# Fourier layer of a fused operator and token kernel: one matmul of 384 columns for all twelve ky of an image, and intermediate results kept contiguous in k

## The chip, the cores and the metric

The kernel runs on one core of a Trainium2 chip. The metric is the device time of one execution in microseconds (us), as the median of several runs. Engines are named as in the profile: PE is TensorE with its matmuls, PEld its weight loads, DVE is VectorE, ACT is ScalarE, POOL is GpSimd, SP is SyncE, which issues the transfers.

## The reference

Sixty-four images of 64 x 64 pixels with 3 channels go through a Fourier neural operator: a linear map to 32 channels, a layer norm, four layers, and a small perceptron that gives one value for each pixel. The rows of pixels are then joined with 77 text tokens and pass through global attention, a mixture of experts, head attention and a second set of experts. The change touches only the four operator layers:

```
x_ft = rfft2(x)
out_ft[:, :, :12, :12]  = einsum('bixy,ioxy->boxy', x_ft[:, :, :12, :12],  w1)
out_ft[:, :, -12:, :12] = einsum('bixy,ioxy->boxy', x_ft[:, :, -12:, :12], w2)
x1 = irfft2(out_ft)
h = gelu(layer_norm(x1 + conv(x)))      (no gelu in the last layer)
```

So each channel image is taken to 24 x 12 modes (24 kx along h, 12 ky along w), the channels are mixed mode by mode with complex weights, and the result is taken back.

## The kernel before, in words

**Tiling.** The 64 images are done in four octets of 16. An octet is four tiles of four images (TILE_IMG = 4), 128 partitions = 4 images x 32 channels, and 4096 pixels in the free dimension. Two tiles form a pair (PAIR = 2), and the two pairs are called sides. Each octet runs a first norm and four layers (a hardware loop, index `it` from 0 to 15 over the whole program), then the perceptron. Everything is fp32 around the change. All engines run lists written out by hand, with semaphores between them.

**One layer, up to the mixing of channels** (`layer_step` on PE and DVE):
1. DVE transposes Z in blocks of 32 x 32 into ZW (`turn`, L633, 8 pieces of 2048 elements, four of them after the norm has ended), so that w stands on the partitions.
2. PE transforms along w (`along_w`, L405, 32 x 32 tiles, 512 columns = 32 h x 16 channels, accumulated over the two halves v of w). A call is for a side and for a group of 16 channels. A result has (k, real or imaginary) on the partitions, 24 of 32 used, and (h, channel) in the columns.
3. DVE transposes that back out of PSUM (`keep_u`, L687, 16 pieces of 512 elements a layer: i = 0 to 3 are side 0 group 0, 4 to 7 side 0 group 1, 8 to 11 side 1 group 0, 12 to 15 side 1 group 1). It reads PSUM with a step of 16 elements (h inside, channel outside), and writes k inside. `U[side]` holds them in ZW with a step of 64 elements (256 bytes) between neighbours in k and with the channels side by side. The first four pieces stand inside `norm` on DVE, at its end (L648), ahead of the last four turns.
4. PE transforms along h (`along_h`, L423, two row halves of 64 partitions x 128, 192 columns = 6 ky x 32 channels). Its result has kx (and real, imaginary) on the partitions. `BANKS` gives four banks of PSUM to each half.
5. DVE transposes the result (`kept`, L701, 16 pieces of 384 elements a layer), so that the channels stand on the partitions, into MB. Reads of PSUM are contiguous, and writes are runs of 32 contiguous elements.
6. PE mixes the channels (L463, 144 matmuls of 32 columns a layer, in two parts of 6 ky each). Part 0 waits for `v_kept` 6 of 8, part 1 for all 8.

**Order.** PE may start `along_w(1, group, 0)` when the third pair of turns is done, and `along_w(1, 1, 0)` when all eight pieces of side 0 are out of PSUM (`u_kept` 4 x (group + 1), L440). `along_h` takes the banks that `keep_u` of side 1 has left (L413), and on side 1 the banks that L701 has left (L415). In the trace each fp32 matmul stands as two records.

The layout of the intermediate results is set by two lines ahead of the engines' lists:

```
U = [lane[:, 128 * o:128 * o + 128, 0:32].rearrange("p (i k) c -> p i c k", k=32) for o in range(SIDES)]
MB = lane[:, 0:MODES * OCT, 32:64].rearrange("p (k b) x -> p k b x", b=OCT)
```

`lane` is ZW seen as 256 rows of 64 elements in each partition. SR holds ten rows of 512 elements, the squares (SQ, the first five) and reciprocal roots (RS) of the norm; its first six also hold YT[1] later in the layer.

Of the kernel before, what the change touches and what calls it, by code (L numbers as in the profile page):

```python
# [16 lines left out]
BATCH, SIDE, CH = 64, 64, 32  # L17
LAYERS, MODES = 4, 12
PIX = SIDE * SIDE
OCT = 16  # L20
TILE_IMG = P // CH
TILES = OCT // TILE_IMG
PAIR = 2
SIDES = TILES // PAIR
# [4 lines left out]
KRI = 2 * MODES  # L29
# [191 lines left out]
def operator(nc, din, hid, prm, tab, fc0c, fc1g, n_oct=N_OCT):  # L221

    t = lambda name: tab[:, TABLE_AT[name][0]:sum(TABLE_AT[name])]
    q = lambda name, rows=P: prm[0:rows, PRM[name][0]:sum(PRM[name])]
    tok = hid.rearrange("(b s) d -> b (s d)", s=SEQ)
    with ExitStack() as ctx:
# [7 lines left out]
        SR = sb("SR", [P, 2 * YB, CHUNK])  # L234
        SQ, RS = SR[:, 0:YB, :], SR[:, YB:2 * YB, :]
        HALF_KY = MODES // 2
# [2 lines left out]

        zw = ZW[:, :, :].rearrange("p t n -> p (t n)")  # L240
        lane = zw.rearrange("p (r l) -> p r l", l=64)
        U = [lane[:, 128 * o:128 * o + 128, 0:32].rearrange("p (i k) c -> p i c k", k=32) for o in range(SIDES)]
        MB = lane[:, 0:MODES * OCT, 32:64].rearrange("p (k b) x -> p k b x", b=OCT)
        Y = [a.rearrange("p (y b) x -> p y b x", b=OCT) for a in (lane[:, 0:96, 0:32], lane[:, 96:192, 32:64])]
        YT = [YT0[:, :, :, :], SR[:, 0:6, :].rearrange("p a n -> p (a n)").rearrange("p (y b x) -> p y b x", b=OCT, x=32)]
# [10 lines left out]
        PS = ctx.enter_context(nc.psum_tensor("PS", [P, 8, CHUNK], F32))  # L256
# [10 lines left out]
        NCH = TILES * CHUNKS  # L267
# [40 lines left out]
        BANKS = ((2, 3, 4, 7), (0, 1, 5, 6))  # L308
# [65 lines left out]
        def _(pe):  # L374
# [21 lines left out]
            def layer_step(it, n):  # L396
# [10 lines left out]
                                mm.then_inc(u_mm, 1)  # L407

                def along_h(side, half):
                    for img in range(TILE_IMG):  # L410
                        if img % 2 == 0:
                            if side == 0:
                                pe.wait_ge(u_kept, it * 16 + 8 + 4 * half + img + 2)  # L413
                            else:
                                pe.wait_ge(v_kept, it * 8 + 2 * half + img // 2 + 1)  # L415
                            pe.sem_inc(passed, 1)
                        for ri in range(2):
                            for g in range(PAIR):
                                rows = slice(SIDE * g, SIDE * g + SIDE)
                                bank, at = BANKS[half][2 * (img // 2) + g], HALF_KY * CH * (img % 2)  # L420
                                k0 = 2 * HALF_KY * half + ri
                                frm = U[side][rows, img, :, k0:k0 + 2 * HALF_KY - 1:2].rearrange("p c k -> p k c")
                                mm = pe.matmul(PS[:, bank, at:at + HALF_KY * CH], t(f"fh{ri}")[rows, :], frm, start=(ri == 0), stop=(ri == 1))  # L423
                        if img % 2 == 1:
                            mm.then_inc(v_mm, 1)


                pe.wait_ge(turned, it * HALVES + 4)
# [21 lines left out]

                pe.wait_ge(weights_signed, it + 1)
                for part in range(2):
                    pe.wait_ge(v_kept, it * 8 + 2 * part + 6)
                    pe.sem_inc(passed, 1)
                    for y in range(HALF_KY):
                        for x in range(HALF_KX):
                            for odd in range(2):
                                ky, kx = HALF_KY * part + y, 2 * x + odd
                                to = slice(64 * odd, 64 * odd + 64)
                                bank, at = MIX_BANKS[part][y // 2], 2 * OCT * (HALF_KX * (y % 2) + x)  # L460
                                result = PS[to, bank, at:at + 2 * OCT].rearrange("p (s b) -> p s b", b=OCT)
                                images = MB[:, ky, :, kx:kx + 17:16].rearrange("p b s -> p s b")
                                mm = pe.matmul(result, WS[:, MODES * ky + kx, :], images, start=True, stop=True)  # L463
                    mm.then_inc(mix_mm, 1)

                for unit, (half, g) in enumerate(T_UNITS):
# [9 lines left out]
                    for y in range(HALF_KY):  # L476
                        at = CHUNK * T_SLOTS[unit % 4] + P * y
                        mm = pe.matmul(psf[:, at:at + P], YT[half][:, y, TILE_IMG * g:TILE_IMG * (g + 1), :], t("ih"), start=True, stop=True)
# [9 lines left out]
                for u in range(TILES * N_HBLK // 4):  # L488
# [6 lines left out]
                    g = u // 4  # L495
# [129 lines left out]
        def _(dve):  # L625
            def norm(n, it=None):
# [8 lines left out]
                for c in range(NCH + 1):  # L635
# [7 lines left out]
                    if c >= 1:  # L643
# [2 lines left out]
                        z = pixels(ZT, v)  # L646
                        dve.scalar_tensor_tensor(out=z, in0=of_bank(SQ[:, v % YB, :]), scalar=1.5, in1=z, op0=ALU.subtract, op1=ALU.mult).then_inc(norm_done, 1)  # L647
                    if c == NCH and it is not None:  # L648
                        for i in range(4):
                            keep_u(it, i)  # L650
                    for k in range(HALVES):
# [37 lines left out]
            def layer_step(it, n, layer, last):  # L689
# [2 lines left out]
                for i in range(4, 16):  # L692
                    keep_u(it, i)
                for side in range(SIDES):
                    for half in range(2):
                        for pair in range(TILE_IMG // 2):
                            dve.wait_ge(v_mm, it * 8 + 4 * side + 2 * half + pair + 1)
                            for g in range(PAIR):
                                frm = PS[:, BANKS[half][2 * pair + g], 0:2 * HALF_KY * CH].rearrange("p (b k c) -> p b k c", b=2, c=CH)
                                b0 = TILE_IMG * (PAIR * side + g) + 2 * pair  # L700
                                kept = dve.transpose(MB[:, HALF_KY * half:HALF_KY * (half + 1), b0:b0 + 2, :].rearrange("p k b x -> p b k x"), frm)  # L701
                            kept.then_inc(v_kept, 1)

                for part in range(2):
                    dve.wait_ge(mix_mm, it * 2 + part + 2)
# [3 lines left out]
                    for side in range(SIDES):  # L709
                        b = slice(8 * side, 8 * side + 8)  # L710
# [1107 lines left out]
```

## Time and profile before

| what | value |
|---|---|
| median of 3 runs | 5884.48 us (5876.71 to 5885.25) |
| the profiled execution's own time | 5900.01 us |
| its span in the profile | 5898.2 us |
| mean granted TensorE clock | 0.924 of full |
| PE busy | 4890.0 us (83%), 48958 records |
| PEld busy | 2897.4 us (49%) |
| DVE busy | 3429.5 us (58%) |
| ACT busy | 3497.3 us (59%) |
| POOL busy | 137.0 us (2%) |

Busy is the time in which an engine executes something; the shares are averages over stages with different limits. The operator takes the first 60% of the span or so and the token stages the rest. In groups of instructions a row gives the busy time together and the mean duration of one instruction; in the timeline neighbouring instructions of a kind are merged into one row.

### The profile page before, as it was taken

How to read it: one execution, taken by the hardware profiler on the slowest of the kernel's cores; microseconds unless marked ns; L12 is line 12 of the kernel's file. 1: busy time of each engine (PE TensorE's matmuls, PEld its weight loads, DVE VectorE, ACT ScalarE, POOL GpSimd, SP SyncE). 2: the span in 40 equal slices, each digit the busy share in tenths (PEclk: the TensorE clock that was granted, in tenths of full speed). 3: DMA queues.
4: the chain of work that ended last, by engine and by line, in shares of the span. 5: the costliest groups of instructions: out<-in, count | busy, mean ns of one | idle time of the engine just before them, and what ended most of it. 6: DMA issues, size and time to landing. Idle time of an engine off the chain costs nothing. (4 is left out here: it accounts for less than half of the span.)

```text
span 5898.2 us, 120639 instructions
## 1 busy us (share of the span) xinstructions
PE 4890.0 (83%) x48958; PEld 2897.4 (49%) x48958; DVE 3429.5 (58%) x4681; ACT 3497.3 (59%) x5936; POOL 137.0 (2%) x21
## 2 busy tenths in 40 slices
PE   1888898888897898897898894999999993687686
PEld 0577762677752677752777741333333332265322
DVE  7877759777759777769777765000000005567555
ACT  1656667555677555578555574666666662354343
POOL 0000000000000000000000000000000000000000
PEclk9899899898998998998999997999999996899899
DMA  2000010000010000010000011000000000030000
GB/s 104 33 33 33 1 58 35 33 33 33 1 58 35 33 34 33 1 58 35 33 33 33 1 59 38 1 1 1 2 1 1 1 1 1 3 33 4 1 1 16
DMA packets 46366, 140.96 MB, mean 24 GB/s; under 512 B 38032, under 2 KB 40272, under 8 KB 41040
## 3 DMA queue, kind: packets, MB, share of 16 engines
q1 hardware_dynamic: 45840, 133.08, 6.3%
q8 instruction: 436, 7.14, 0.5%
q14 instruction: 90, 0.74, 0.0%
HBM read 127.36 MB, written 6.98 MB: 23 GB/s over the span
## 5 line engine op out<-in xcount | busy, mean ns | idle before, releaser
L1082 ACT ACTIVATE E<-att_ps 128x512 f32<-128x512 f32 x1278 | 750.3, 593 | 383.7 <-PE att_ps L1033 383.5
L513 PE MATMUL PS<-Z,conv_now 128*128 128x128 f32 x4096 | 805.2, 278 | 13.4 <-DVE Z L638 13.4
L387 PE MATMUL PS<-SR,tab 128*128 128x512 f32 x1280 | 701.6, 635 | 125.9 <-ACT SR L575 96.9
L514 PE MATMUL PS<-tab,ZW 96*128 96x128 f32 x4096 | 803.7, 278 | 0.0
L513 PEld LDWEIGHTS PS<-Z,conv_now 128*128 128x128 f32 x4096 | 666.6, 194 | 253.1 <-issue 217.7
L1033 PE MATMUL att_ps<-queries,XP 64*64 64x512 f32 x5112 | 732.5, 600 | 34.6 <-issue 32.2
L1045 PE MATMUL att_ps<-E,XB 64*64 64x512 f32 x5112 | 728.4, 608 | 18.6 <-ACT E L1082 12.0
L638 DVE SCALAR_TENSOR_TENSOR Z<-PS,vecs_now,SR 128x512 f32<-128x512 f32 x640 | 478.4, 747 | 411.7 <-ACT SR L579 411.7
L514 PEld LDWEIGHTS PS<-tab,ZW 96*128 96x128 f32 x4096 | 632.6, 194 | 0.0
L575 ACT ACTIVATE SR<-PS,vecs_now 128x512 f32<-128x512 f32 x640 | 435.6, 682 | 214.9 <-PE PS L514 191.7
L1097 DVE COPY sums_feature<-att_ps 128x512 f32<-128x512 f32 x18 | 12.4, 691 | 940.0 <-PE att_ps L1045 940.0
L579 ACT ACTIVATE SR<-PS,epsb 128x512 f32<-128x512 f32 x640 | 437.3, 683 | 78.5 <-PE PS L387 78.1
L581 ACT ACTIVATE SR<-SR,epsb 128x512 f32<-128x512 f32 x640 | 462.1, 722 | 20.8
L647 DVE SCALAR_TENSOR_TENSOR Z<-SR,Z 128x512 f32<-128x512 f32 x640 | 454.3, 712 | 0.0
L641 DVE SCALAR_TENSOR_TENSOR SR<-PS,SR 128x512 f32<-128x512 f32 x640 | 440.6, 688 | 1.4
L1033 PEld LDWEIGHTS att_ps<-queries,XP 64*64 64x64 f32 x5112 | 252.4, 135 | 346.2 <-issue 330.0
L1045 PEld LDWEIGHTS att_ps<-E,XB 64*64 64x64 f32 x5112 | 175.8, 133 | 444.9 <-issue 439.8
L405 PE MATMUL PS<-ZW,tab 32*32 32x512 f32 x4096 | 216.1, 880 | 199.9 <-DVE ZW L633 135.6
L323 ACT COPY ZW<-PS 128x384 f32<-128x384 f32 x64 | 51.5, 929 | 514.3 <-PE PS L463 514.3
L387 PEld LDWEIGHTS PS<-SR,tab 128*128 128x128 f32 x1280 | 209.3, 200 | 199.2 <-ACT SR L575 171.3
L633 DVE STREAM_TRANSPOSE ZW<-Z 128x2048 f32<-128x2048 f32 x128 | 283.6, 2271 | 28.2 <-ACT Z L567 28.2
L608 ACT ACTIVATE SR<-PS,prm 128x1024 f32<-128x1024 f32 x256 | 271.2, 1111 | 20.4 <-PE PS L529 20.4
(251 smaller groups left out, 6923.2 us busy)
## 6 DMA issues: line engine op xcount, KB each, us to landing
WS<-in_spec SPq DMA_DIRECT2D x16, 4608.0 KB, 14.6
ZW<-in_pix SPq DMA_DIRECT2D x20, 2048.0 KB, 15.3
tpr<-in_tokprm SPq DMA_DIRECT2D x1, 2939.0 KB, 9.5
att<-XP SPq DMA_DIRECT2D x9, 256.0 KB, 3.9
mha_v<-att SPq DMA_DIRECT2D x8, 288.0 KB, 8.6
result<-H SPq DMA_DIRECT2D x1, 2240.0 KB, 12.0
hid<-in_txt SPq DMA_DIRECT2D x4, 308.0 KB, 3.9
hid<-Z SPq DMA_DIRECT2D x64, 16.0 KB
```

Source lines behind the costliest of these rows:

```text
L387: pe.matmul(PS[:, YB + v % VB, :], t("mean"), SQ[:, v % YB, :], start=True, stop=True).then_inc(var_done, 1)
L513: pe.matmul(block, conv[:, :], pixels(ZT, c)[:, HBLK * k:HBLK * k + HBLK, :], start=True, stop=False)
L514: mm = pe.matmul(block, TT[0:HBLK * KRI, g, 4 * j + k, :], table, start=False, stop=True)
L575: act.activation(SQ[:, c % YB, :], PS[:, c % YB, :], ACT.Square, bias=vecs[:, 0:1]).then_inc(sq_done, 1)
L579: act.activation(RS[:, v % YB, :], PS[:, YB + v % VB, :], ACT.Abs_reciprocal_sqrt, bias=epsb[:, 0:1]).then_inc(root_done, 1)
L581: act.activation(SQ[:, v % YB, :], RS[:, v % YB, :], ACT.Square, bias=epsb[:, 1:2], scale=0.5 ** 0.5).then_inc(half_square_done, 1)
L638: dve.scalar_tensor_tensor(out=pixels(ZT, c), in0=of_bank(PS[:, c % YB, :]), scalar=vecs[:, 0:1], in1=of_bank(RS[:, c % YB, :]), op0=ALU.a ...
L641: dve.scalar_tensor_tensor(out=SQ[:, c % YB, :], in0=PS[:, YB + c % VB, :], scalar=LN_EPS, in1=SQ[:, c % YB, :], op0=ALU.add, op1=ALU.mult ...
L647: dve.scalar_tensor_tensor(out=z, in0=of_bank(SQ[:, v % YB, :]), scalar=1.5, in1=z, op0=ALU.subtract, op1=ALU.mult).then_inc(norm_done, 1)
L1033: mm = pe.matmul(ps[H2 * side:H2 * side + H2, j % 4, :], XF[r:r + H2, at:at + H2], Q[r:r + H2, half, :], start=True, stop=True)
L1045: mm = pe.matmul(ps[to:to + H2, 4 + 2 * half + r, :], X[rows, j, :], E[rows, j % 4, :], start=(p == 0), stop=(j >= NJ - 2))
L1082: act.activation(E[:, j % 4, :], ps[:, j % 4, :], ACT.Exp, accum_out=SUM[:, j, bass.ds(n, 1)]).then_inc(weighed, 1)
```

## The change

Four things are done.

- `along_h` takes all 12 ky of an image in one matmul of 384 columns, channel outside and ky inside, where it took 6 ky of an image in 192 columns. The moving operand is now read with every second element of U (real or imaginary part), contiguous otherwise. There are half as many matmuls, and each fills 384 columns of one bank. A call of `along_h` is for two images, not for a half of the ky of four.
- `U` is contiguous in k. Side 0 lies in SR (its first eight rows), side 1 in the lanes of ZW with k inside and one channel for each row of 64.
- The transposes of the result (L701 before) are for one image with its 12 ky. They read PSUM with a step of 12 elements, and write runs of 32 as before. Sixteen pieces of 384 elements a layer remain.
- Two waits: both parts of the mixing wait for all of `v_kept` (8), and DVE waits for its own last `norm_done` ahead of the first four `keep_u`, since they now write into SR, which the end of the norm reads.

```
-        U = [lane[:, 128 * o:128 * o + 128, 0:32].rearrange("p (i k) c -> p i c k", k=32) for o in range(SIDES)]
+        U = [SR[:, 0:8, :].rearrange("p a n -> p (a n)").rearrange("p (i c k) -> p i c k", c=CH, k=32),
+             lane[:, 0:128, 0:32].rearrange("p (i c) k -> p i c k", c=CH)]
...
                 def along_h(side, half):
-                    for img in range(TILE_IMG):
-                        if img % 2 == 0:
-                            if side == 0:
-                                pe.wait_ge(u_kept, it * 16 + 8 + 4 * half + img + 2)
-                            else:
-                                pe.wait_ge(v_kept, it * 8 + 2 * half + img // 2 + 1)
-                            pe.sem_inc(passed, 1)
+                    for img in (2 * half, 2 * half + 1):
+                        if side == 0:
+                            pe.wait_ge(u_kept, it * 16 + 8 + 4 * half + 2 * (img % 2) + 2)
+                        else:
+                            pe.wait_ge(v_kept, it * 8 + img + 1)
+                        pe.sem_inc(passed, 1)
                         for ri in range(2):
                             for g in range(PAIR):
                                 rows = slice(SIDE * g, SIDE * g + SIDE)
-                                bank, at = BANKS[half][2 * (img // 2) + g], HALF_KY * CH * (img % 2)
-                                k0 = 2 * HALF_KY * half + ri
-                                frm = U[side][rows, img, :, k0:k0 + 2 * HALF_KY - 1:2].rearrange("p c k -> p k c")
-                                mm = pe.matmul(PS[:, bank, at:at + HALF_KY * CH], t(f"fh{ri}")[rows, :], frm, start=(ri == 0), stop=(ri == 1))
-                        if img % 2 == 1:
-                            mm.then_inc(v_mm, 1)
+                                frm = U[side][rows, img, :, ri:ri + KRI - 1:2]
+                                mm = pe.matmul(PS[:, BANKS[half][2 * (img % 2) + g], 0:MODES * CH], t(f"fh{ri}")[rows, :], frm, start=(ri == 0), stop=(ri == 1))
+                        mm.then_inc(v_mm, 1)
...
-                    pe.wait_ge(v_kept, it * 8 + 2 * part + 6)
+                    pe.wait_ge(v_kept, it * 8 + 8)
...
                     if c == NCH and it is not None:
+                        dve.wait_ge(norm_done, (n + 1) * NCH)
                         for i in range(4):
                             keep_u(it, i)
...
                 for side in range(SIDES):
-                    for half in range(2):
-                        for pair in range(TILE_IMG // 2):
-                            dve.wait_ge(v_mm, it * 8 + 4 * side + 2 * half + pair + 1)
-                            for g in range(PAIR):
-                                frm = PS[:, BANKS[half][2 * pair + g], 0:2 * HALF_KY * CH].rearrange("p (b k c) -> p b k c", b=2, c=CH)
-                                b0 = TILE_IMG * (PAIR * side + g) + 2 * pair
-                                kept = dve.transpose(MB[:, HALF_KY * half:HALF_KY * (half + 1), b0:b0 + 2, :].rearrange("p k b x -> p b k x"), frm)
-                            kept.then_inc(v_kept, 1)
+                    for img in range(TILE_IMG):
+                        dve.wait_ge(v_mm, it * 8 + 4 * side + img + 1)
+                        for g in range(PAIR):
+                            frm = PS[:, BANKS[img // 2][2 * (img % 2) + g], 0:MODES * CH].rearrange("p (c k) -> p k c", c=CH)
+                            kept = dve.transpose(MB[:, :, TILE_IMG * (PAIR * side + g) + img, :], frm)
+                        kept.then_inc(v_kept, 1)
```

On DVE, at the end of a norm, the list of the kernel before reads (PS is PSUM, the numbers behind a row are partitions and the shape of the free dimension):

```order
L647 SCALAR_TENSOR_TENSOR Z<-SR,Z 128x16x32 [waits corrected] x2
L685 ISA
L687 STREAM_TRANSPOSE ZW<-PS 128x16x32 [waits u_mm]
L687 STREAM_TRANSPOSE ZW<-PS 128x16x32 x3
L630 REGISTER_ALU
```

and that of the changed kernel:

```order
L644 SCALAR_TENSOR_TENSOR Z<-SR,Z 128x16x32 [waits corrected] x2
L646 ISA
L683 ISA [waits norm_done]
L685 STREAM_TRANSPOSE SR<-PS 128x512 [waits u_mm]
L685 STREAM_TRANSPOSE SR<-PS 128x512 x3
```

The order of the four transposes is the same; the wait for `norm_done` has come in ahead of them, and they write to SR as one contiguous run, not to ZW in two dimensions.

On PE, at the end of `along_h` and the beginning of the mixing, the list before is

```order
L415 REGISTER_ALU
L423 MATMUL PS<-ZW,tab 128x192 [waits v_kept]
L423 MATMUL PS<-ZW,tab 128x192 x7
L423 MATMUL PS<-ZW,tab 128x192 [waits v_kept]
L423 MATMUL PS<-ZW,tab 128x192 x7
L451 REGISTER_ALU
L463 MATMUL PS<-ZW,WS 64x32 [waits weights_signed,v_kept]
L463 MATMUL PS<-ZW,WS 64x32 x71
```

and now

```order
L415 REGISTER_ALU
L421 MATMUL PS<-ZW,tab 128x384 [waits v_kept]
L421 MATMUL PS<-ZW,tab 128x384 x3
L421 MATMUL PS<-ZW,tab 128x384 [waits v_kept]
L421 MATMUL PS<-ZW,tab 128x384 x3
L448 REGISTER_ALU
L460 MATMUL PS<-ZW,WS 64x32 [waits weights_signed,v_kept]
L460 MATMUL PS<-ZW,WS 64x32 x71
```

The waits stand at the same places, with four matmuls of 384 columns behind each where there were eight of 192. The wait ahead of the mixing reads alike and now asks for the last piece.

## Rows read from the trace of the kernel before

**Rows 1.** Page, span and busy time of each engine.
```profile
span 5898.2 us, 120639 instructions
...
PE 4890.0 (83%) x48958; PEld 2897.4 (49%) x48958; DVE 3429.5 (58%) x4681; ACT 3497.3 (59%) x5936; POOL 137.0 (2%) x21
```

**Rows 2.** Timeline of PE in one layer: start us, us, instructions, [idle before <-releaser].
```profile
199.65 2.34 PE L405 MATMUL PS<-ZW,tab 32*32 32x512 f32 x64 [1.37 <-DVE SR L641]
208.76 2.02 PE L405 MATMUL PS<-ZW,tab 32*32 32x512 f32 x32 [6.78 <-DVE ZW L633]
213.15 2.02 PE L405 MATMUL PS<-ZW,tab 32*32 32x512 f32 x32 [2.37 <-DVE ZW L633]
216.84 4.08 PE L405 MATMUL PS<-ZW,tab 32*32 32x512 f32 x64 [1.67 <-DVE ZW L687]
220.85 11.22 PE L423 MATMUL PS<-ZW,tab 64*128 64x192 f32 x128
232.00 8.78 PE L463 MATMUL PS<-ZW,WS 128*64 128x32 f32 x288
```

**Rows 3.** Timeline of DVE in the same layer.
```profile
197.60 0.68 DVE L647 SCALAR_TENSOR_TENSOR Z<-SR,Z 128x512 f32<-128x512 f32 x1
...
199.46 1.28 DVE L647 SCALAR_TENSOR_TENSOR Z<-SR,Z 128x512 f32<-128x512 f32 x2
200.66 3.64 DVE L687 STREAM_TRANSPOSE ZW<-PS 128x512 f32<-128x512 f32 x4
204.17 8.83 DVE L633 STREAM_TRANSPOSE ZW<-Z 128x2048 f32<-128x2048 f32 x4
213.10 7.01 DVE L687 STREAM_TRANSPOSE ZW<-PS 128x512 f32<-128x512 f32 x8
221.03 3.78 DVE L687 STREAM_TRANSPOSE ZW<-PS 128x512 f32<-128x512 f32 x4 [0.92 <-PE PS L405]
224.67 4.70 DVE L701 STREAM_TRANSPOSE ZW<-PS 128x384 f32<-128x384 f32 x10
...
230.82 1.05 DVE L701 STREAM_TRANSPOSE ZW<-PS 128x384 f32<-128x384 f32 x2 [0.25 <-PE PS L423]
232.12 1.05 DVE L701 STREAM_TRANSPOSE ZW<-PS 128x384 f32<-128x384 f32 x2 [0.25 <-PE PS L423]
```

**Rows 4.** Waits, whole span: us in total, times, longest us.
```profile
PE PS L405 <- DVE ZW L633: 135.6, 32, 6.8
PE PS L405 <- DVE ZW L687: 26.7, 16, 1.7
```

**Rows 5.** DVE groups by form, whole span: busy us, mean ns of one.
```profile
L633 DVE STREAM_TRANSPOSE ZW<-Z 128x2048 f32<-128x2048 f32 x128 | 283.6, 2271 | 28.2 <-ACT Z L567 28.2
L687 DVE STREAM_TRANSPOSE ZW<-PS 128x512 f32<-128x512 f32 x256 | 231.5, 1017 | 19.8 <-PE PS L405 19.7
L701 DVE STREAM_TRANSPOSE ZW<-PS 128x384 f32<-128x384 f32 x256 | 125.5, 549 | 9.7 <-PE PS L423 9.2
L717 DVE COPY ZW<-PS 96x512 f32<-96x512 f32 x128 | 87.6, 684 | 117.0 <-PE PS L499 117.0
L323 DVE COPY ZW<-PS 128x384 f32<-128x384 f32 x32 | 29.3, 915 | 59.4 <-PE PS L463 59.4
```

**Rows 6.** Timeline of DVE, a chain in which each instruction waits for the one before.
```profile
30.53 0.69 DVE L668 TENSOR_TENSOR ZW<-ZW,YT 32x512 f32<-32x512 f32 x1
31.25 0.88 DVE L666 CAST YT<-ZW 32x512 bf16<-32x512 f32 x2
```

**Rows 7.** Windows of PE: window, length, busy (records), granted clock, DMA share, GB/s.
```profile
204.00:208.00 4.00, 0.00 (x0) 0.62 0.00 0
...
214.00:217.00 3.00, 1.33 (x48) 0.50 0.00 0
217.00:221.00 4.00, 4.00 (x66) 0.50 0.01 4
221.00:222.00 1.00, 1.00 (x8) 0.50 0.00 0
222.00:232.00 10.00, 10.00 (x124) 1.00 0.01 2
```

**Rows 8.** Timeline of ACT in the same layer, the last four pieces that the turns read.
```profile
197.67 8.04 ACT L567 ACTIVATE Z<-Z,vecs_now 128x2048 f32<-128x2048 f32 x4
```

## The prediction

> **What bounds the kernel now.** I read the page first, then the timeline of one layer of the operator on PE and on DVE, then the waits and the groups of DVE by form, and the granted clock last. PE is busy for 83% of the span [rows 1], but the stage that is changed isn't where PE is full. In the layer shown PE is idle ahead of L405: 6.78 us and 2.37 us for the turns of L633, and 1.67 us for the eighth L687 [rows 2]. Over the whole span these are 135.6 us and 26.7 us in 32 and 16 waits [rows 4], so every one of the 16 layers has them. In that stretch DVE sets the pace: four L687, four L633 and eight more L687 follow each other without a gap from 200.66 to 220.11 [rows 3]. From 220.85 on PE sets it: 11.22 us of L423, then L463 at once at 232.00 [rows 2], while DVE waits for PE with its last L701 [rows 3].
>
> **The change, part by part.** A layer's gain or loss is the shift of L463's start (232.00), as all that follows it hangs on it unchanged; there are 16 layers.
>
> *1. L687 writes contiguously (gain).* Start to start, four L633 of 2048 elements take (8.83 - 2.27) / 3 = 2.19 us each, and ten L701 of 384 elements (4.70 - 0.55) / 9 = 0.46 us [rows 3, 5]. Both write runs of at least 32 elements. Between them lie 1.04 ns an element and 0.06 us for the instruction. Eight L687 of 512 elements take (7.01 - 1.02) / 7 = 0.86 us each, so 1.56 ns an element, half as much again. An L687 differs from the others in two things: it reads PSUM with a step of 64 bytes, and it writes with a step of 256 bytes. The change removes the second alone. Which of the two costs is the question of this case. The nearest row is L323: a copy that reads PSUM contiguously and writes single elements with a step of 256 bytes; it takes 915 ns for 384 elements, where L717, contiguous on both sides, takes 684 ns for 512 [rows 5]. With the same 1.04 ns an element L717 has 0.15 us of its own, and L323 then pays 2.0 ns an element. The strided write alone so explains all that L687 pays. I take the strided read as free and L687 as 0.06 + 512 x 1.04 ns = 0.60 us, 0.27 us less. Bounds: no gain (the read holds the rate at 1.56) and 0.27 us.
>
> What of it is on the path: the first four stand ahead of the last four turns, 4 x 0.27 = 1.1 us. The turns can follow, as ACT's last pieces end at 205.71 and the last turn begins near 209.6 [rows 8, 3]. The next four stand ahead of the third call of L405 (216.84). With both, that call would start 2.2 us sooner, at 214.6; the call before it would end at 213.15 - 1.1 + 2.02 = 214.1 and does not hold it up. L687 number 9 to 16 are hidden: PE works meanwhile. So the gain is 2.2 us a layer.
>
> *2. The wait for `norm_done` (loss).* The last two L647 start 0.60 us apart, at 0.68 us each [rows 3]; in a chain with such waits the next instruction starts 0.72 us after one of 0.69 us [rows 6], so 0.03 us after its end and not 0.08 us ahead of it. That is 0.1 us a layer, on the path where DVE is the one that is late. What is queued behind it are the four L687 and the four turns, for which PE waits. Bounds: 0 (where L687 waits for PE anyway) and 0.2.
>
> *3. The mixing waits for all eight `v_kept` (loss).* Before, L463 began when PE had finished L423, at 232.00, and the last pair of L701 ran beside it from 232.12 to 233.17 [rows 2, 3]. Now it must end first. That pair costs 1.2 us, with 0.1 us from semaphore to matmul: PE idles for 1.25 us a layer. Bounds: 1.2 and, if L701 becomes slower, 1.7.
>
> *4. Half as many matmuls along h (small gain).* The columns are the same, 64 x 192 = 32 x 384. At the full clock, from 222.0 to 232.07, about 121 of the 128 records ran, 83 ns each [rows 2, 7]. At half the clock two rounds of 512 columns took 2.02 us (32 records on 16 tiles) [rows 2], 2.0 ns a column, so at most 1.0 ns at the full clock, as the end of the last one is counted in. Two row halves side by side then give up to 192 x 1.0 / 2 = 95 ns a record. So the columns can explain all of the 83 ns. I take 0.2 us a layer for what stands between records; bounds 0 and 1.0 us, a tenth of the stretch. `v_mm` is raised after as many columns as before (4 x 384 = 8 x 192), so no wait inside the stretch moves.
>
> *5. L701 reads PSUM with a step of 48 bytes.* By the same reasoning as in 1, nothing. The cover is thin, though: a pair of L701 takes 0.92 us while PE needs 11.22 / 8 = 1.4 us for the columns of one. Bounds: nothing, and 384 x (1.56 - 1.04) ns = 0.2 us each, 16 of them.
>
> *6. The clock.* PE is granted half the clock from its idle time (204 to 208) until 222.0, 1.15 us into L423 [rows 7]. As its work now comes closer together, it may rise sooner relative to that work; L405's last call (4.08 us at half clock) could give up to 1 us. I count nothing.
>
> Sum: 2.2 - 0.1 - 1.25 + 0.2 = 1.05 us a layer, 16.8 us in all. The profiled execution's own time is 5900.0 us (span 5898.2 and 1.8 around it), so it would become 5883 us; it was 15.5 us above the median of the runs, 5884.5, which would become 5867.7. What is late next is the same chain: the turns, 2.2 us each, for which PE still waits some 6 us, and which nothing here touches.
>
> The Trainium skill, PSUM — Partial Sum Buffer, Specifications (TRN2), gives PSUM lines of 8 bytes and says that any access to it that isn't contiguous slows matmuls significantly; SBUF — State Buffer, Door 1: The DMA port swizzle (why `[64,N]` ≈ `[32,N]`), asks for two hits on each SBUF line of 16 bytes. For SBUF, L323's 2.0 ns against 1.04 agrees. Carried over to DVE's reads of PSUM the first would leave L687 where it is and slow L701; no row here separates the two. The sum by that rule is rival A's, 3.4 us a layer slower; by L323's row it is the 1.05 us faster above.
>
> **Rivals.**
>
> *A. The strided read holds the rate (slower).* Then L687 stays at 0.86 us, since the faster of its two sides no longer matters, and L701 becomes 0.06 + 384 x 1.56 ns = 0.66 us. The place is the stretch along h: DVE must do four L687 (3.5 us, from 0.2 us after L423's start) and 16 L701 (10.6 us), with 0.1 us until L463 starts. That is 14.4 us from L423's start at 220.95, so 235.4 in place of 232.00: 3.4 us a layer, 54 us in all, 5939 us. It decides from the point at which L687 and L701 together outlast PE: 4 x L687 + 16 x L701 over about 12 us, which is 1.4 ns an element. For it: L687's read step is the largest in PSUM of any transpose here, and a single slow rate can come from either side. Against it: L323 pays at least as much with no strided read at all.
>
> *B. The read costs part of it (no change).* At 1.3 ns an element L687 takes 0.73 us and gains 0.13 us, so 8 x 0.13 = 1.05 us. A pair of L701 takes 1.1 us, PE still covers them, and the last pair costs 1.4 us. With 2 and 4: 1.05 - 0.1 - 1.4 + 0.2 = -0.25 us, 4 us slower over 16 layers: 5888 us.
>
> *C. The matmul pays for its moving operand (slower).* It read runs of 32 elements and now reads every second one. If columns became a quarter slower, L423's 10 us at full clock would become 12.5, 40 us in all, less the 17 gained: 5907 us. L463 reads its moving operand with steps of 256 bytes, at 8.78 / 288 = 30 ns a record of 32 columns [rows 2]; with two column halves side by side that bounds it at 61 ns for 32 columns, 1.9 ns each, which would not show a cost up to twice. So it can't be excluded, but steps of 8 bytes are far milder.
>
> **How the numbers follow.** What a measurement of this kernel can tell from no change is about 0.2%, 12 us. The forecast, with 0.7 to 1.6 us a layer (11 to 26 us) from its bounds and the clock, has a chance of 0.55; of this 0.48 is beyond 12 us. A has 0.25, B 0.13, C 0.07, most of it slower. Faster 0.48, within 0.19 (0.07 from the forecast, 0.11 from B, 0.01 from C), slower 0.33. The forecast's own range is 5857 to 5876; cases of both signs hold most of the chance, so the range goes from 5853 (1.9 us a layer) to 5945 (A with 0.2 us more in a layer): what it leaves out is the far side of C and more clock than I count.
>
> **What would show it.** In the changed profile L687's transposes at about 0.68 us mean (1.02 before) show step 1, and L701's at 0.55 step 5. Between its first four and the turns 2.4 us should lie, not 3.5. PE's wait for the eighth L687 should fall from 1.7 to about 0.5 us, the first L463 should have a new wait of 1.2 us on DVE, and 64 records of 384 columns should take 10.5 to 11 us. I am wrong if the transposes that read PSUM with a step stay at 1.0 us and those of 384 elements rise to 0.75 us; then L463 waits for DVE for 4 us or more.

## The result, and the profile after

The changed kernel takes 5836.65 us (median of 6 runs, 5834.02 to 5838.85) against 5883.89 us for the kernel before (6 runs): a ratio of 0.992, 95% interval 0.9907 to 0.9933, or 47 us less. The forecast of 5867.7 us had the sign right and the size at a third, and 5836.65 lies below the range (5853 to 5945). The two profiled executions are 61.1 us apart in their spans, 5898.2 and 5837.1 us, as that of before was 15.5 us above its median, and that of the changed kernel 2.2 us above its own.

The groups of DVE by form in the changed kernel answer to [rows 5]:

```profile
L697 DVE STREAM_TRANSPOSE ZW<-PS 128x384 f32<-128x384 f32 x256 | 129.7, 555 | 21.5 <-PE PS L421 21.1
L685 DVE STREAM_TRANSPOSE SR<-PS 128x512 f32<-128x512 f32 x128 | 80.2, 684 | 6.1 <-PE PS L406 5.2
L685 DVE STREAM_TRANSPOSE ZW<-PS 128x512 f32<-128x512 f32 x128 | 79.6, 680 | 24.2 <-PE PS L406 24.2
```

The transposes of 512 elements fell from 1017 to 682 ns, and those of 384, which now read PSUM with a step, stayed at 555 ns (549 before). The timeline of PE in the same layer, for [rows 2]:

```profile
207.99 2.02 PE L406 MATMUL PS<-ZW,tab 32*32 32x512 f32 x32 [5.93 <-DVE ZW L630]
212.38 2.02 PE L406 MATMUL PS<-ZW,tab 32*32 32x512 f32 x32 [2.36 <-DVE ZW L630]
214.97 4.03 PE L406 MATMUL PS<-ZW,tab 32*32 32x512 f32 x64 [0.57 <-DVE SR L685]
218.93 5.49 PE L421 MATMUL PS<-SR,tab 64*128 64x384 f32 x32
224.26 5.63 PE L421 MATMUL PS<-ZW,tab 64*128 64x384 f32 x32
231.08 8.70 PE L460 MATMUL PS<-ZW,WS 128*64 128x32 f32 x288 [1.19 <-issue]
```

and that of DVE, for [rows 3]:

```profile
199.54 1.28 DVE L644 SCALAR_TENSOR_TENSOR Z<-SR,Z 128x512 f32<-128x512 f32 x2
200.95 2.51 DVE L685 STREAM_TRANSPOSE SR<-PS 128x512 f32<-128x512 f32 x4
203.39 8.85 DVE L630 STREAM_TRANSPOSE ZW<-Z 128x2048 f32<-128x2048 f32 x4
212.33 2.50 DVE L685 STREAM_TRANSPOSE SR<-PS 128x512 f32<-128x512 f32 x4
...
229.93 1.05 DVE L697 STREAM_TRANSPOSE ZW<-PS 128x384 f32<-128x384 f32 x2 [0.32 <-PE PS L421]
```

The reader should see four things. Between the first L685 and the turns lie 2.44 us, not 3.51. The wait for the eighth transpose is 0.57 us, not 1.67. L460 has a wait of 1.19 us that the profile calls issue, while the last pair of L697 runs from 229.93 to 230.98. And L460 starts at 231.08, 0.92 us sooner, where 1.05 was forecast. This layer went as the forecast has it. So where do 61 us come from?

Three points in both timelines cut the span (last L463 or L460; first matmul of the global attention; start of its last copy, L1097 or L1093):

| stretch | before | after | gain |
|---|---|---|---|
| to the last matmul of the mixing | 3339.9 | 3307.9 | 32.0 |
| from there to the global attention | 317.6 | 318.6 | -1.0 |
| global attention | 1236.3 | 1208.6 | 27.7 |
| the rest | 1004.4 | 1002.0 | 2.4 |

The operator gained 32 us where the forecast had 17, and the global attention, whose code was not touched, gained 28. These are parts of 61 us between two single executions, not of the 47 us between the medians. Inside the operator, summed over 16 layers: from the end of a norm to the first matmul along h 327.8 to 287.1 us (2.54 us a layer less, forecast 2.1); from there to the mixing 177.8 to 195.4 (1.10 more, forecast 1.05); the rest of the layers, untouched, 2624.9 to 2616.2 in 15 stretches (8.7 less, forecast 0). The front of the profiled execution of before was a long one: in three kernels below whose front is the same (the run with the wait of the mixing alone, and the two with 96 matmuls added to the kernel before) it sums to 322.3 to 326.0 us, so 2 to 5 of the 40.7 us are not the change's.

### The profile page after: what moved, and what is told of

It reads as the page before. It is cut to its first block and busy times, and to the rows that moved or that the text cites. A ratio compares the mean times of both kernels' runs of the same rounds, so it can differ in the third digit from the quotient of the medians.

```text
span 5837.1 us, 118607 instructions
## 1 busy us (share of the span) xinstructions
PE 4862.1 (83%) x47934; PEld 2803.0 (48%) x47934; DVE 3363.8 (58%) x4681; ACT 3499.4 (60%) x5936; POOL 136.5 (2%) x21
## 5 line engine op out<-in xcount | busy, mean ns | idle before, releaser
L1029 PE MATMUL att_ps<-queries,XP 64*64 64x512 f32 x5112 | 719.6, 594 | 24.6 <-ACT E L1078 16.0
L1041 PE MATMUL att_ps<-E,XB 64*64 64x512 f32 x5112 | 717.7, 604 | 16.1 <-ACT E L1078 10.8
L1093 DVE COPY sums_feature<-att_ps 128x512 f32<-128x512 f32 x18 | 12.5, 692 | 932.2 <-PE att_ps L1041 932.2
L406 PE MATMUL PS<-ZW,tab 32*32 32x512 f32 x4096 | 208.8, 854 | 166.4 <-DVE ZW L630 120.7
```

The source lines that it names most:

```text
L1029: mm = pe.matmul(ps[H2 * side:H2 * side + H2, j % 4, :], XF[r:r + H2, at:at + H2], Q[r:r + H2, half, :], start=True, stop=True)
L1041: mm = pe.matmul(ps[to:to + H2, 4 + 2 * half + r, :], X[rows, j, :], E[rows, j % 4, :], start=(p == 0), stop=(j >= NJ - 2))
```

## The experiments

My theory for the layer was T: the contiguous write of U gains, the late mixing loses. The rivals were that the wide matmuls bring the gain (R1), and that waits are hidden anyway (R2). For what T left over, theory C is the granted clock, and P is where PE's loops stand in its code. Three lengths come back in each run: the front of a layer (from the end of a norm to the first matmul along h), the stretch along h, and the global attention. "At full clock" means that time of the stretch at half the clock is counted half. All ratios are against runs of the kernel before on the same chip.

**The wait of the mixing alone.**

```
-                    pe.wait_ge(v_kept, it * 8 + 2 * part + 6)
+                    pe.wait_ge(v_kept, it * 8 + 8)
```

> The kernel before with one line of the change: both parts of the mixing wait for all eight v_kept. Theory T (the layer's time is the sum of front gap, stretch along h and wait ahead of the mixing): PE idles about 1.2 us ahead of each of 16 first L463, so 19 us slower, near 5903 us. Rival R2 (the wait is hidden by what comes later, since the mixing's copies wait for PE anyway): within 5 us of before.

5905.3 us, ratio 1.0027 (1.0017 to 1.0036), 16 to 18 us slower. In the timeline of PE the mixing waits 1.20 us in a layer, as in the changed kernel:

```profile
221.00 11.44 PE L423 MATMUL PS<-ZW,tab 64*128 64x192 f32 x128
233.64 2.57 PE L463 MATMUL PS<-ZW,WS 128*64 128x32 f32 x80 [1.20 <-issue]
```

Term 3 is right, and R2 falls.

**Contiguous U, with halves of ky as before.** The changed kernel's U, matmuls of 192 columns with the channel outside, and the first part of the mixing after six pieces.

```
-  frm = U[side][rows, img, :, k0:k0 + 2 * HALF_KY - 1:2].rearrange("p c k -> p k c")
+  frm = U[side][rows, img, :, k0:k0 + 2 * HALF_KY - 1:2]
...
-  frm = PS[...].rearrange("p (b k c) -> p b k c", b=2, c=CH)
+  frm = PS[...].rearrange("p (b c k) -> p b k c", b=2, c=CH)
```

> Contiguous U and the wait for norm_done as in the change, but matmuls of 192 columns for six ky of an image and the mixing's first part after six of eight v_kept, as before. Theory T: all that the change gained comes from the contiguous write of U, and the late start of the mixing costs 1.1 us a layer, so this is 17 to 20 us faster than the changed kernel, near 5818 us. Rival R1 (half as many matmuls of twice the columns brought the gain): it falls back to 5870 us or more.

5853.5 us, ratio 0.9933 (0.9921 to 0.9945). It is 34 us faster than before, so R1 falls: the wide matmuls are not needed. But it is slower than the changed kernel, not 18 us faster. Its last mixing ends at 3301 us, 7 us sooner than the changed kernel's 3308; 26 us went in the global attention, which takes 1234 us here (1208.6 in the changed kernel). Of the 1.2 us a layer that the early mixing gives back, 0.7 is lost along h: the stretch takes 11.76 us a layer on average (11.02 in the changed kernel), or 11.46 against 10.95 at full clock.

**Contiguous U alone, and strided U alone.** In the first the matmuls keep their order (ky outside, channel inside) over the new U; in the second the changed kernel gets U with k outside again, in the same buffers.

```
-  U = [SR[...].rearrange("p (i c k) -> p i c k", c=CH, k=32), lane[:, 0:128, 0:32].rearrange("p (i c) k -> p i c k", c=CH)]
+  U = [SR[...].rearrange("p (i k c) -> p i c k", c=CH, k=32), lane[:, 0:128, 0:32].rearrange("p (i k) c -> p i c k", k=32)]
```

> The kernel before with U contiguous in k alone (and the wait for norm_done): matmuls of 192 columns with ky outside and channel inside, so that the moving operand is read with a step of 128 bytes (side 0) or 256 bytes (side 1). Theory T with a moving operand whose step is free: the same as the run with halves, near 5818 us, and the stretch along h takes 10.7 to 11.2 us. Rival R3 (PE pays for a step of 128 bytes and more): the stretch along h takes over 13 us, and the time is 5850 us or more.

> The changed kernel with k outside in U again (neighbours in k 128 bytes apart in SR, 256 bytes in ZW), in the same buffers, with the 384-column matmuls. Theory T: the transposes of 512 elements return to a mean of about 1.0 us, PE starts along h 2.2 to 2.5 us later in each layer, and the late mixing stays: 5895 to 5910 us. Rival R1 (the wide matmuls brought the gain): it stays within 10 us of the changed kernel's 5837 us.

6005.0 us (ratio 1.0198, 1.0185 to 1.0211) and 6053.8 us (1.0277, 1.0264 to 1.0291). Both are far slower. The first goes the way of R3; for the second T's 5895 to 5910 us is missed by over 140 us, as T had no price for what PE pays. The groups of the first, then of the second, by form:

```profile
L689 DVE STREAM_TRANSPOSE SR<-PS 128x512 f32<-128x512 f32 x128 | 80.1, 682 | 5.8 <-PE PS L406 4.7
...
L424 PE MATMUL PS<-SR,tab 64*128 64x192 f32 x1024 | 171.4, 503 | 0.0
L424 PE MATMUL PS<-ZW,tab 64*128 64x192 f32 x1024 | 170.1, 500 | 0.0
```

```profile
L685 DVE STREAM_TRANSPOSE SR<-PS 128x512 f32<-128x512 f32 x128 | 117.2, 1044 | 6.4 <-PE PS L406 5.2
L685 DVE STREAM_TRANSPOSE ZW<-PS 128x512 f32<-128x512 f32 x128 | 116.6, 1032 | 14.1 <-PE PS L406 14.1
...
L421 PE MATMUL PS<-SR,tab 64*128 64x384 f32 x512 | 170.8, 830 | 0.0
L421 PE MATMUL PS<-ZW,tab 64*128 64x384 f32 x512 | 168.4, 820 | 0.0
```

Two prices come out clean. On DVE a transpose of 512 elements takes 1.04 us when it writes with a step (of 128 bytes in SR as of 256 in ZW), and 0.68 us when it writes contiguously, with the same strided read. On PE the stretch along h takes 21.0 to 21.2 us a layer, twice as long, when the moving operand has a step of 128 bytes or more, at 192 columns as at 384. So U had to be contiguous in k for DVE and be read along k by PE: over the new U, reading across k loses 117 us, and over a U with k outside, reading along k loses 166 us. Matmuls of 384 columns that read the old U along the channel, in runs of 32 as before, were not run, so what they would give alone is not shown. The Trainium skill, SBUF — State Buffer, Door 1: The DMA port swizzle (why `[64,N]` ≈ `[32,N]`), has full rate only from two accesses to a line of 16 bytes on. For the steps of 128 bytes and more the trace agrees, on both engines. For a step of 8 bytes, with two elements of fp32 on such a line, it does not quite: PE pays 0.35 us of 10.6 there, as the next run shows. Rival C of the prediction put a quarter on that step, and 3% came.

**Real and imaginary parts apart.** The table of the transform along w gives all real parts, then all imaginary ones, so that the matmul of 384 columns reads runs of 12.

```
-    fw = np.zeros((2, TILE_IMG, 32, 16, 2))
+    fw = np.zeros((2, TILE_IMG, 32, 2, 16))
...
-                                frm = U[side][rows, img, :, ri:ri + KRI - 1:2]
+                                frm = U[side][rows, img, :, 16 * ri:16 * ri + MODES]
```

> The changed kernel with real and imaginary parts apart in k, so that the matmul of 384 columns reads runs of 12 contiguous elements. Theory M: the stretch along h goes from 10.95 to 10.7 us at full clock, 4 us in all, 5833 us. Rival (384 columns in runs of 12 cost nothing extra either way): 10.95 us and 5837 us.

5833.5 us, ratio 0.9907 (0.9891 to 0.9922). The stretch along h takes 10.60 us on average, all at full clock, against 10.95, which five kernels with this code agree on. So a step of 8 bytes costs 0.35 us a layer. That is why term 4 did not pay: the half as many matmuls read every second element, and their stretch got 0.1 to 0.2 us longer at full clock (10.74 before, and 10.8 in three other kernels with the old stretch), not 0.2 us shorter. The 3 us between the medians are within what the runs scatter; the stretch is what shows it.

**Code placement.** 32 matmuls of 32 columns on PE, first ahead of the loop over octets, where PE waits for pixels:

```
+            for _ in range(32):
+                pe.matmul(PS[:, 0, 0:32], t("center"), tab[:, 0:32], start=True, stop=True)
             pe.sem_inc(mix_mm, 1)
```

> The changed kernel with 32 matmuls of 32 columns ahead of the loop over octets on PE, where PE waits for the first pixels: they cost nothing there, and bring PE's list back to the length of the kernel before (the change took 32 matmuls from the body of a layer). Placement theory P (the 27 us that the global attention, untouched, is shorter in the changed kernel hang on where its loop stands in PE's code): the global attention returns to about 1235 us, with PE held for about 4 us at issue once in each round of its loop, and the kernel to about 5863 us. Rival R6 (the attention's length hangs on when it starts, against the phase of the clock, or differs by chance): it stays at 1208 us and 5837 us, as it starts at the same time.

5916.5 us, ratio 1.0037 (1.0025 to 1.0049): slower than the kernel before, and 80 us slower than the changed kernel, where P had 5863 us. The attention takes 1235.1 us, as P said. The operator, which P was silent on, lost 57 us. The timeline of PE in the second layer shows where:

```profile
362.35 1.14 PE L406 MATMUL PS<-ZW,tab 32*32 32x512 f32 x28 [2.57 <-DVE SR L640]
365.36 6.35 PE L406 MATMUL PS<-ZW,tab 32*32 32x512 f32 x100 [1.87 <-issue]
```

28 records after the layer's loop has jumped back, PE stands for 1.87 us at issue, with nothing to wait for. In the first layers of an octet, which no jump precedes, the front takes 17.2 to 18.2 us as in the changed kernel; in the others 20.0 to 21.9. That is 34 of the 57 us. PE stands a second time in the same twelve layers, within the mixing, for 0.8 to 1.4 us (12 us in all); the rest, some 11 us, was not taken apart.

To leave the operator alone, the same 32 stand behind the loop over octets in the next run, and 96 in the kernel before.

> The changed kernel with 32 matmuls of 32 columns on PE behind the loop over octets and ahead of the token stages, where PE is idle for 80 us. The operator's loops stand where they stood, everything behind them stands where it stood in the kernel before. Placement theory P: the operator stays as in the changed kernel (last L460 at 3308 us), the global attention returns from 1208 to about 1235 us, and the kernel is at 5863 us. Rival R6 (the attention's length hangs on when it starts): 1208 us and 5837 us.

> The kernel before with 96 such matmuls at the same place, four times 32 less 32: if a block of code of four times 32 matmuls' instructions (or a part of it) is what placement repeats with, the attention's loop now stands as in the changed kernel. Theory P with that period: the attention takes 1208 us and the kernel 5857 us. P with another period: 1235 us, 5887 us, and only the run that pads the changed kernel speaks.

The first took 5864.5 us (ratio 0.9956, 0.9943 to 0.997), with the attention at 1233.3 us. The second took 5895.7 us (1.0007, 0.9997 to 1.0016): the attention is short, 1212.5 us, but the 96 matmuls made the gap ahead of it 350.0 us instead of 317.6. I had taken PE for idle there; the token stages wait for its list to end. In a last pair they stand in the first norm of the token stages, with zeros as operands, where PE has no work; here it is the kernel before, and the best version follows further down:

> The kernel before with the same 96 matmuls in the first norm of the token stages. Theory P: the attention falls from 1236 to 1209 us with nothing of the change in it, and the kernel to 5860 us; the change itself is then worth the 23 us or so that remain to 5837 us. Rival R6: 5887 us.

5872.2 us, ratio 0.9955 (0.9941 to 0.9969), attention 1208.7 us. Nothing of the change is in it. The waits of four kernels tell the two lengths apart; before, the changed kernel, the changed kernel with 32 behind the octets, and before with 96 in the norm:

```profile
PE att_ps L1033 <- issue: 32.2, 10, 4.2
```

```profile
PE att_ps L1029 <- ACT E L1078: 16.0, 7, 2.5
PE att_ps L1029 <- issue: 6.3, 4, 1.8
```

```profile
PE att_ps L1031 <- issue: 32.8, 10, 4.0
```

```profile
PE att_ps L1047 <- ACT E L1096: 15.6, 7, 2.6
PE att_ps L1047 <- issue: 6.1, 4, 1.8
```

In the long form PE stands for 3.8 to 4.2 us at issue at each of the seven jumps back of the attention's loop; in the short form it stands 2.1 to 2.6 us there, most often for ACT. Over the seven that makes 11 of the 27.7 us. The long stop has a second price. The same place in the timeline of PE before, the matmuls behind the stop:

```profile
4138.77 1.99 PE L1033 MATMUL att_ps<-queries,XP 64*64 64x512 f32 x8 [3.80 <-issue]
4140.50 1.96 PE L1045 MATMUL att_ps<-E,XB 64*64 64x512 f32 x8
```

Eight records take 1.99 us where they take 1.09 at the upper clock. In all 50 us of the attention were granted half the clock before, and 17 us after, which costs another 16 us. An fp32 matmul stands as four records, two of them weight loads. The change took 32 matmuls (128 records) from the body of a layer, and with that moved all code behind it. The long form came with the code where it was before (also when 32 were put back), the short form 128 records ahead of that or 384 behind, which fits a pattern that repeats after 512 records or a half of it, not after 128. All 18 kernels of this case, with those further down, agree, whatever else differs in them: in eight the attention's loop stands 0 to 24 records behind its place in the kernel before, and it takes 1229 to 1236 us; in ten it stands 96 to 128 ahead or 384 to 416 behind, and it takes 1205 to 1213 us. The place of the code is so shown to be the cause. How it acts, by the fetching of instructions after a jump for instance, is not shown; no row names it.

**Keeping the clock up.** Six matmuls into a free bank in PE's first gap of each layer:

```
+                    if group == 0:
+                        for _ in range(6):
+                            pe.matmul(PS[:, BANKS[0][0], :], t("center"), tab[:, 0:CHUNK], start=True, stop=True)
                     pe.wait_ge(turned, it * HALVES + 6)
```

> The kernel before with six matmuls of 512 columns added in each layer, whose result is overwritten: they go to a bank that the first four transposes of 512 elements have left, ahead of the wait for the third pair of turns, where PE is idle for 4.6 us. Clock theory C (what the change gained in the operator beyond the shift of the work is granted clock): the clock stays at its upper level up to the stretch along h, L405's last call takes 2.1 us in place of 4.1, and the front of each layer gets 2.0 us shorter, so the operator gains 30 to 35 us and the kernel is near 5852 us. Rival R4 (the clock does not sit on the path there, DVE does): 5885 us or slower by what the added matmuls delay, up to 20 us.

> The changed kernel with the same six matmuls. Theory C: front of each layer 1.7 to 2.0 us shorter, 28 to 32 us in the operator, near 5807 us if the global attention keeps its 1208 us. Rival R4: 5837 us or slower.

> The run with halves (192 columns, first part of the mixing after six v_kept) with the same six matmuls. Theory C: the stretch along h then runs at the full clock from its start, as in the changed kernel, and takes 11.1 us in place of 11.8; the operator ends 10 to 20 us sooner than that of the changed kernel with six matmuls. Rival R5 (192 columns cost PE more at any clock): the stretch stays at 11.7 us. For the whole time it matters which of its two lengths the global attention takes, 1208 or 1235 us: 5795 or 5822 us.

5891.7 us (0.9994, 0.9985 to 1.0004), 5847.5 us (0.9922, 0.9908 to 0.9936) and 5866.8 us (0.9948, 0.9934 to 0.9961). There is no gain in any, as R4 had it. The time at half clock in the operator (up to the last mixing) fell from 536 to 389 us in the first and from 474 to 372 in the second, but the matmuls that got faster were the two calls of L405 ahead of the last, which wait for DVE afterwards. After the second gap of 2.3 us the clock was often down again, and the last call took 3.7 us in the first (4.0 without the six) and 3.6 in the second, as without them. In the third the clock did not stay up either: the stretch along h of the halves took 11.84 us, or 11.44 at full clock as in the run with halves (11.46). So the halves cost 0.5 us more than the changed kernel's 10.95 at any clock (rival R5). With two more matmuls in the second gap, which add zeros:

```
                     along_w(1, group, 0)
+                    if group == 0:
+                        for _ in range(2):
+                            pe.matmul(PS[:, BANKS[0][0], :], t("iw")[96:128, 0:P], tab[96:128, 0:CHUNK], start=False, stop=False)
```

> The changed kernel with six matmuls in the first gap of PE in each layer and two in the second (these add zeros, from rows of the table that are zero, to the bank that is being filled), so that PE has no idle time of over 1.5 us there. Theory C (part of the change's gain is that L405's last call runs at the upper clock sooner): the call takes 2.1 us in place of 3.4 us, the stretch along h starts 1.3 us sooner in each layer, and the operator gains 20 us; near 5817 us if placement leaves the rest alone (the eight matmuls add 32 instructions to the layer's body). Rival R4: the front of a layer stays at 17.9 us and the time at 5837 us or more.

5843.1 us, ratio 0.9903 (0.9888 to 0.9918), the changed kernel's own ratio (0.992) within its interval. That misses the 5817 us of C. In the first layer the call does what C says; the timeline of PE:

```profile
213.76 2.34 PE L406 MATMUL PS<-ZW,tab 32*32 32x512 f32 x64 [1.44 <-DVE SR L691]
216.03 5.49 PE L421 MATMUL PS<-SR,tab 64*128 64x384 f32 x32
```

The call takes 2.34 us, not 4.03. But on average over the layers it takes 3.25 us (3.60 in the changed kernel, 4.00 before), as in other layers the clock went down all the same: the call at 1233.8 us takes 4.08 us. The front got only 0.3 us shorter, and the stretch along h 0.2 us longer. So clock on the path is worth up to 1.7 us a layer, and these matmuls don't secure it.

**The best version.** Halves of ky, early mixing, real and imaginary parts apart, and the 96 matmuls; first behind the octets, then in the norm, then with the eight in PE's gaps.

> The run with halves, with the real parts of all ky side by side and then the imaginary ones (the table of the transform along w gives them in that order), so that the moving operand is read in runs of 6 contiguous elements, and with 96 small matmuls behind the octets. Theory M (an 8-byte step of the moving operand costs PE the 0.3 to 0.7 us a layer by which the stretch along h is longer than before, at the same clock): it returns from 11.5 to 10.8 us at full clock, the operator gains 10 us over the run with halves (5853 us), so near 5843 us, and 5815 us if the attention takes 1208 us. Rival R5 (not the step costs, but runs of only six elements): it stays at 11.4 us.

> The run with halves and contiguous runs of ky, with its 96 small matmuls (here 32 x 32, with zeros) moved into the first norm of the token stages, where PE has nothing to do. In the run before they cost 31 us between the operator and the attention. Placement theory P: the attention keeps 1209 us, the gap ahead of it returns from 350 to 319 us, and the kernel comes to 5816 us, the fastest so far. Rival: the idle time there is used up in another way, and it stays at 5847 us.

> Both together: halves, contiguous runs of ky, the 96 matmuls in the norm, and the eight matmuls in PE's gaps. Theories C and P: the last call of L406 falls from 3.3 to 2.1 us, and the kernel is 15 to 20 us below the run without the eight, near 5798 us. Rival R4: within 5 us of the run without them, or slower by their own cost.

5847.5 us (0.994, 0.9927 to 0.9954), with a gap of 349.5 us ahead of the attention; 5830.1 us (0.9888, 0.9873 to 0.9903), with 318.4 us; and 5826.0 us (0.9875, 0.986 to 0.989). The stretch along h is back at 10.67 us at full clock in the first two, so M holds against R5: six contiguous elements read as fast as 32 (10.74 to 10.8). On the day of the last two the kernel before took 5897 us, so ratios are what compares: 0.9888 and 0.9875 beat the changed kernel's 0.992, and the eight warm-up matmuls are not shown to help: the last two intervals overlap, as R4 had it, and the last call of L406, which C put at 2.1 us, took 3.7 us (3.45 without the eight). The second missed its 5816 us by 14 us; the kernel before was itself some 10 us slower than in the earlier runs.

## Why the prediction was wrong, by its own steps

*Term 1* (2.2 us a layer) was right in mechanism and size: L687 fell by 0.34 us in duration and 0.26 us start to start, and the strided read of PSUM costs DVE nothing in 512 elements with a step of 64 bytes, and 6 ns in 384 with one of 48 (549 to 555 ns). L323's row had pointed there: the strided write alone could explain the rate. The run with U strided again in the changed kernel shows it, 1.04 us with the same read. Rivals A and B fell with it. The Trainium skill, PSUM — Partial Sum Buffer, Specifications (TRN2), says of matmuls that accesses with a step are slowed; DVE's reads here are not.

*Term 2* was 0.1; the first L685 starts 0.2 us later behind the norm. *Term 3* was right: 1.19 us seen, 1.20 alone. *Term 4* had the wrong sign: 0.1 to 0.2 us a layer longer at full clock, for the step of 8 bytes. It didn't show in the stretch's length (11.19 us before, 11.02 after), since half-clock time within it fell from 0.90 to 0.13 us a layer.

*Step 6, the clock, counted nothing* and is the first that failed in size. PE's idle time ahead of the last call of L405 shrank from 1.67 to 0.57 us, and the clock came up sooner relative to the work: the last call went from 4.00 to 3.60 us on average. That is the 0.4 us by which the front gained more than forecast, and another 0.4 us hid term 4's loss; 13 us in all. These are readings of the traces; none of the runs with added matmuls could hold the clock up, so no experiment sets this apart. I had written that it could give up to 1 us and left it out of the sum.

*The premise that all behind L463 hangs on its start unchanged* is the step that cost the range: with the 13 us of the clock alone the forecast of 5867.7 would have come to 5855 us, still inside it. 27.7 us of the 61 are the global attention, and two pairs of kernels show that code placement alone makes and unmakes them: 1208.6 to 1233.3 us with 32 matmuls added, 1236.3 to 1208.7 us with 96 added to the kernel before. Of the gain of 0.8%, about 0.45% (the ratio of the kernel before with its code moved, 0.9955) is to be had without the change. The range had no term for it, and neither had any rival. So the forecast had the right sign by a sound sum for the layer, but nearly half of what was measured was luck to it.

What stays open: the 8.7 us in the untouched parts of the layers, which differ by up to 22 us between kernels (2615 to 2637 us) and were not taken apart, and what the pattern of placement is.

A few figures of the prediction are off by little and decide nothing. In rival A, L423 starts at 220.85 and not at 220.95, so it is 3.3 us a layer; the rate from which A decides comes to 1.3 ns an element with the 0.06 us of each instruction counted, not 1.4; and 11 to 26 us off 5884.5 are 5858 to 5873, where it has 5857 to 5876.

## What to carry to other kernels

Write in the order in which the next engine reads, and have it read contiguously: in these runs a step of 128 bytes or more in SBUF made a DVE transpose take half as long again and doubled the matmuls' stretch, while DVE read PSUM with a step at next to no cost. Before believing a few tenths of a per cent on a kernel with loops written out over hundreds of instructions, compare the length of the stages that were not touched: a shift of the code behind the edit can be worth as much as the edit. And forecast PE's stretches at both levels of the clock where the edit closes an idle gap ahead of them.

## What the runs showed of the hardware

- DVE's transpose of fp32: 1.04 to 1.05 ns an element with writes in runs of 32 and more, also where PSUM is read with a step of 64 bytes; 384 elements read with a step of 48 bytes took 555 ns, against 549 read contiguously. 1.56 ns an element with writes 128 or 256 bytes apart.
- PE's moving operand in fp32: 10.6 us for the stretch along h at full clock with runs of 12 elements (10.7 with 6, 10.7 to 10.8 with 32), 10.95 with a step of 8 bytes and 12 in a row, 11.46 with 6 in a row, 21.1 with a step of 128 bytes and more.
- PE stood for 1.9 us (loop over layers) or 4 us (loop of the attention) at issue near the start of a round of a loop in one placement of its code and not in another. The operator was 57 us longer in such a placement and the attention 24 to 28 us, the granted half clock behind the stop included.
